# A conditioned linear layer and a recurrence on one core: b2 turned first, W2 in eight equal loads, the last piece in whole products, another split of the layer products

### What does this kernel compute?

```python
# x: (2, 1024, 256), cond: (2, 256), RANK = 8
def layer0(x, ada_emb, base_layer, w1, b1, w2, b2, ln_g, ln_b):
    b, t, d = x.shape
    ae = layernorm(ada_emb, ln_g, ln_b)
    h = gelu(ae @ w1 + b1)                       # (2, 256)
    xw = h @ w2 + b2                             # w2: 256 x 4096
    x_a, x_b = split(xw, 2, axis=-1)             # each reshaped to (2, 256, 8)
    layer = base_layer[None] + einsum('bdr,bkr->bdk', x_a, x_b)
    return x + einsum('btc,bco->bto', x, layer)

def layer1(x, h0, Wx, Wh, b):                    # 1024 steps in sequence
    step: next_h = tanh(prev_h @ Wh + x_t @ Wx + b)
    return all next_h

x = x + layer0(x, cond, ...)
x = x + layer1(x, cond, ...)
```

### What was edited?

Four things are changed. b2 is loaded third, ahead of W2, and the program for TensorE turns it, and places a part of the zeros, ahead of the transposes for the layer norm; the remaining zeros stand ahead of the product with w1, and VectorE copies b2 to its place ahead of the first low part. W2 comes in eight loads of 1024 columns (512 KB) where it came in seven of 512, 1024 and 256 KB. The last piece is still split by ScalarE and VectorE in two halves, but TensorE waits for both halves and multiplies the piece whole, with 16 products where it took 16 for each half. In half A the products with the layer go behind the steps 9 to 13 in shares of 8, 5, 5, 7 and 7.

```diff
@@ -118,7 +118,7 @@
 
 
         s_cond, s_vec, s_w1, s_b2, s_base = sem("s_cond"), sem("s_vec"), sem("s_w1"), sem("s_b2"), sem("s_base")
-        s_w2 = [sem(f"s_w2_{n}") for n in range(7)]
+        s_w2 = [sem(f"s_w2_{n}") for n in range(4 * NM)]
         s_wh, s_wx, s_b, s_bw = sem("s_wh"), sem("s_wx"), sem("s_b"), sem("s_bw")
 
         s_ident = sem("s_ident")
@@ -161,6 +161,7 @@
         s_fill = sem("s_fill")
         s_b2turn, s_b2seed = sem("s_b2turn"), sem("s_b2seed")
         s_xhi0, s_yhi0, s_ylo0, s_yrest = sem("s_xhi0"), sem("s_yhi0"), sem("s_ylo0"), sem("s_yrest")
+        s_zero = sem("s_zero")
         s_laysum, s_mark, s_basein = sem("s_laysum"), sem("s_mark"), sem("s_basein")
         s_seed = [sem("s_seed0"), sem("s_seed1")]
 
@@ -179,17 +180,12 @@
 
 
 
-        W2_LOADS = [(0, 0, P), (1, 0, P), (0, P, 3 * P), (1, P, 3 * P), (0, 3 * P, 4 * P),
-                    (1, 3 * P, 3 * P + P // 2), (1, 3 * P + P // 2, 4 * P)]
-
-        W2_PIECES = [(0, 0, 0, P), (1, 0, 1, P), (2, 1, 0, P), (2, 2, 0, P), (3, 1, 1, P), (3, 2, 1, P), (4, 3, 0, P),
-                     (5, 3, 1, P // 2), (6, 3, 1, P)]
-
-        def piece(n):
-
-            load, q, k, end = W2_PIECES[n]
-            d = slice(end - P // 2 if n >= 7 else 0, end)
-            return load, q, k, d, slice((q * P + d.start) * RANK, (q * P + d.stop) * RANK)
+        W2_PIECES = [(q, k) for q in range(4) for k in range(NM)]
+
+        W2_PARTS = [(q, k, 0, P) for q, k in W2_PIECES[:-1]] + [(3, 1, 0, P // 2), (3, 1, P // 2, P)]
+
+        def columns(q, d0=0, d1=P):
+            return slice((q * P + d0) * RANK, (q * P + d1) * RANK)
 
         x_rows = x.rearrange("b t (m p) -> t m b p", p=P)
         out_rows = out.rearrange("b t (m p) -> t m b p", p=P)
@@ -212,6 +208,8 @@
 
         TILES = [(mo, ki) for mo in range(NM) for ki in range(NM)]
 
+        LAYER_SHARE = (0, 8, 13, 18, 25, 32)
+
         FILL, FIRST_FILL, LAYERS, SEED = 2, 6, 8, 10
 
         def z_cols(half, u):
@@ -224,18 +222,17 @@
         def _(sync):
 
             def load_w2(n):
-                k, d0, d1 = W2_LOADS[n]
-                part = slice(d0 * RANK, d1 * RANK)
-                sync.dma_start(w2_f[:, k, part], w2[k * P:(k + 1) * P, part]).then_inc(s_w2[n], 16)
+                q, k = W2_PIECES[n]
+                sync.dma_start(w2_f[:, k, columns(q)], w2[k * P:(k + 1) * P, columns(q)]).then_inc(s_w2[n], 16)
 
             sync.dma_start(cond_r[:, :], cond).then_inc(s_cond, 16)
             sync.dma_start(vec_r[2 * NM:3 * NM, :], b1.rearrange("(m p) -> m p", p=P)).then_inc(s_vec, 16)
+            sync.dma_start(b2_q[:, :], b2.rearrange("(q n) -> q n", q=4)).then_inc(s_b2, 16)
             load_w2(0)
             sync.dma_start(w1_f[:, :, :], w1.rearrange("(k p) n -> p k n", p=P)).then_inc(s_w1, 16)
-            sync.dma_start(b2_q[:, :], b2.rearrange("(q n) -> q n", q=4)).then_inc(s_b2, 16)
-            for n in range(1, len(W2_LOADS)):
+            for n in range(1, len(W2_PIECES)):
                 load_w2(n)
-                if n == 2:
+                if n == 3:
                     sync.dma_start(x_in[:, :], x_rows[0:BLOCK]).then_inc(s_xload, 16)
             sync.dma_start(base_f[:, :, :], base.rearrange("(k p) n -> p k n", p=P)).then_inc(s_base, 16)
             sync.dma_start(wh_f[:, :, :], wh.rearrange("(k p) n -> p k n", p=P)).then_inc(s_wh, 16)
@@ -400,7 +397,8 @@
                         if u == LAYERS + 1:
                             take(pe, s_xsplit, 1)
                         if LAYERS < u <= LAYERS + 5:
-                            product = layer_products(share(LAYER, 7, u - LAYERS - 1))
+                            begin, end = LAYER_SHARE[u - LAYERS - 1:u - LAYERS + 1]
+                            product = layer_products(LAYER[begin:end])
                         if u == LAYERS + 5:
                             product.then_inc(s_ymm, 1)
 
@@ -409,6 +407,16 @@
             pe.wait_ge(s_cond, 16)
             for k in range(NM):
                 nc.tensor.transpose(p_w[:, k * NB:(k + 1) * NB], cond_r[:, k * P:(k + 1) * P], ident[0:NB, 0:NB])
+            pe.wait_ge(s_zero, 1)
+            pe.wait_ge(s_b2, 16)
+            for r in range(RANK):
+                nc.tensor.transpose(acc[1][:, 64 + 4 * r:64 + 4 * (r + 1)],
+                                    b2_q[:, :].rearrange("q (p r) -> q r p", r=RANK)[:, r, :], ident[0:4, 0:4])
+            pe.wait_ge(s_ones, 3)
+            zeros = ab_st[:, :].rearrange("p q b s r -> p (q b s r)")
+            for k in range(NM):
+                nc.tensor.matmul(pre[B][:, 0, k * D:(k + 1) * D], ident16[:, :], zeros, start=k == 0,
+                                 stop=True, skip_group_check=True)
             pe.wait_ge(s_vec, 48)
             nc.tensor.transpose(p_w[:, 64:64 + 3 * NM], vec_r[:, :], ident[0:3 * NM, 0:3 * NM]).then_inc(s_turn0, 1)
             pe.wait_ge(s_norm, 1)
@@ -418,6 +426,12 @@
             last.then_inc(s_turn0, 1)
 
             pe.wait_ge(s_ae, 1)
+            nc.tensor.matmul(acc[0][:, 64:64 + P], ident16[:, :], zeros[:, 0:P],
+                             start=True, stop=True, skip_group_check=True).then_inc(s_b2turn, 1)
+            for k in range(NM):
+                marked = nc.tensor.matmul(pre[B][:, 1, k * D:(k + 1) * D], ident16[:, :], zeros, start=k == 0,
+                                          stop=True, skip_group_check=True)
+            marked.then_inc(s_mark, 1)
             pe.wait_ge(s_w1, 16)
             for mo in range(NM):
                 for k in range(NM):
@@ -426,33 +440,17 @@
             last.then_inc(s_hmm, 1)
 
 
-            pe.wait_ge(s_ones, 3)
-            zeros = ab_st[:, :].rearrange("p q b s r -> p (q b s r)")
-            for bb in range(NB):
-                for k in range(NM):
-                    marked = nc.tensor.matmul(pre[B][:, bb, k * D:(k + 1) * D], ident16[:, :], zeros, start=k == 0,
-                                              stop=True, skip_group_check=True)
-            marked.then_inc(s_mark, 1)
-            pe.wait_ge(s_b2, 16)
-            for r in range(RANK):
-                nc.tensor.transpose(acc[1][:, 64 + 4 * r:64 + 4 * (r + 1)],
-                                    b2_q[:, :].rearrange("q (p r) -> q r p", r=RANK)[:, r, :], ident[0:4, 0:4])
-            nc.tensor.matmul(acc[0][:, 64:64 + P], ident16[:, :], zeros[:, 0:P],
-                             start=True, stop=True, skip_group_check=True).then_inc(s_b2turn, 1)
-
-
             pe.wait_ge(s_hid, 1)
             pe.wait_ge(s_b2seed, 1)
-            for n in range(len(W2_PIECES)):
-                _, q, k, d, part = piece(n)
+            for n, (q, k) in enumerate(W2_PIECES):
                 if n == 2:
                     turn_x()
                 for pw, ready in ((0, s_w2hi), (1, s_w2lo)):
-                    pe.wait_ge(ready, n + 1)
+                    pe.wait_ge(ready, n + 1 if n < len(W2_PIECES) - 1 else len(W2_PARTS))
                     for r in range(RANK):
                         c = 64 + (q * RANK + r) * 2 * NB
-                        w = w2_s[:, pw, k, part].rearrange("p (d r) -> p r d", r=RANK)
-                        last = nc.tensor.matmul(acc[0][d, c:c + 2 * NB], w[:, r, :],
+                        w = w2_s[:, pw, k, columns(q)].rearrange("p (d r) -> p r d", r=RANK)
+                        last = nc.tensor.matmul(acc[0][:, c:c + 2 * NB], w[:, r, :],
                                                 hid_s[:, k].rearrange("p s b -> p (s b)"),
                                                 start=False, stop=True, skip_group_check=True)
             last.then_inc(s_abcol, 1)
@@ -598,8 +596,9 @@
             nc.scalar.activation(warm[:, :], veps[:, :], ACT.Gelu)
 
             def w2_high(n):
-                load, q, k, d, part = piece(n)
-                act.wait_ge(s_w2[load], 16)
+                q, k, d0, d1 = W2_PARTS[n]
+                part = columns(q, d0, d1)
+                act.wait_ge(s_w2[min(n, len(W2_PIECES) - 1)], 16)
                 nc.scalar.copy(w2_s[:, 0, k, part], w2_f[:, k, part]).then_inc(s_w2hi, 1)
 
             w2_high(0)
@@ -616,7 +615,7 @@
                                      src[:, :, :].rearrange("p k n -> p (k n)"), ACT.Copy,
                                      scale=SCALE).then_inc(s_hi, 1)
 
-            for n in range(1, len(W2_PIECES)):
+            for n in range(1, len(W2_PARTS)):
                 w2_high(n)
                 if n == 5:
                     act.wait_ge(s_xturn, 1)
@@ -781,7 +780,7 @@
                 dve.wait_ge(s_link, count[0])
 
 
-            nc.vector.memset(acc[1][0:NB * 4 * RANK, 0:NB * BLOCK], 0.0)
+            nc.vector.memset(acc[1][0:NB * 4 * RANK, 0:NB * BLOCK], 0.0).then_inc(s_zero, 1)
             dve.wait_ge(s_cond, 16)
             linked(nc.vector.bn_stats(stats[:, :], cond_r[:, :]))
             linked(nc.vector.bn_aggr(mv[:, :], stats[:, :]))
@@ -807,17 +806,18 @@
             last.then_inc(s_ae, 1)
 
             def w2_low(n):
-                load, q, k, d, part = piece(n)
```

(4 more changed lines are left out.)

### What did one profiled run look like?

The page is one execution under the profiler, slowest core; times in us unless marked ns, Lnnn a source line. Parts: engine busy times, 40 slices in busy tenths (PEclk is TensorE's granted clock), DMA queues, the critical chain, the costliest instruction groups (busy, mean ns, idle before and its releaser), DMA issues.

```text
span 761.5 us, 46019 instructions
## 1 busy us (share of the span) xinstructions
PE 694.1 (91%) x18824; PEld 627.9 (82%) x18824; DVE 281.7 (37%) x1546; ACT 500.6 (66%) x5151; POOL 6.2 (1%) x18
## 2 busy tenths in 40 slices
PE   6999999999999999999999999999999999999997
PEld 5888888888888888888888888888888888888886
DVE  6533333333333333333333333333333333333332
ACT  6666666666666666666666666666666666666665
POOL 3000000000000000000000000000000000000000
DMA  8000000000000000000000000000000000000000
GB/s 284 7 8 8 11 11 9 11 7 9 11 11 9 11 8 8 11 11 9 11 9 7 11 11 9 11 9 7 11 11 9 11 10 7 10 11 9 7 8 6
DMA packets 12118, 12.38 MB, mean 16 GB/s; under 512 B 1785, under 2 KB 11012, under 8 KB 11656
## 3 DMA queue, kind: packets, MB, share of 16 engines
q1 hardware_dynamic: 11840, 9.46, 4.1%
q0 software_dynamic: 64, 0.00, 0.0%
q10 hardware_dynamic: 8, 0.00, 0.0%
HBM read 7.36 MB, written 2.10 MB: 12 GB/s over the span
## 4 chain that ended last, share of the span: by engine, by line
PE 76%; ACT 19%; issue 2%; DMA 1%; DVE 1%; SPq 0%
PE acc L350 49%; ACT h_pre L544 19%; PE pre L350 15%; PE pre L323 4%; PE p_w L307 4%; PE p_w L302 2%; DMA w_f<-w_dram 1%; PE p_w L295 1%; PE pre L320 1%; PE acc L455 1%; DVE w_s L812 0%; SPq L229 0%; ACT w_s L603 0%; PE p_w L475 0%; ACT lay_s L558 0%
## 5 line engine op out<-in xcount | busy, mean ns | idle before, releaser
L350 PE MATMUL acc<-h_pre,wh_s 128*128 128x2 f16 x8184 | 379.5, 167 | 57.1 <-ACT h_pre L544 0.2
L544 ACT ACTIVATE h_pre<-pre 128x2 f16<-128x2 f32 x2046 | 240.6, 169 | 247.3 <-PE pre L350 245.1
L350 PEld LDWEIGHTS acc<-h_pre,wh_s 128*128 128x128 f16 x8184 | 296.2, 105 | 120.7 <-ACT h_pre L544 104.5
L713 DVE TENSOR_TENSOR h_lo<-p_f,h_pre 128x4 f16<-128x4 f32 x1024 | 166.1, 162 | 458.5 <-ACT p_f L550 453.6
L350 PE MATMUL pre<-h_rnd,wh_s 128*128 128x2 f16 x4088 | 273.9, 171 | 0.0
L350 PE MATMUL acc<-h_lo,wh_s 128*128 128x2 f16 x4092 | 257.3, 167 | 0.0
L350 PEld LDWEIGHTS pre<-h_rnd,wh_s 128*128 128x128 f16 x4088 | 191.5, 109 | 0.0
L350 PEld LDWEIGHTS acc<-h_lo,wh_s 128*128 128x128 f16 x4092 | 189.0, 106 | 0.1
L554 ACT ACTIVATE h_f<-acc 128x4 f32<-128x4 f32 x1023 | 185.4, 181 | 0.5 <-PE acc L350 0.5
L552 ACT ACTIVATE h_rnd<-acc 128x4 f16<-128x4 f32 x1021 | 172.5, 169 | 0.0
L550 ACT ACTIVATE p_f<-acc 128x4 f32<-128x4 f32 x1022 | 161.5, 158 | 0.0
(11 more groups left out here) (109 smaller groups left out, 156.8 us busy)
## 6 DMA issues: line engine op xcount, KB each, us to landing
w_f<-w_dram SPq DMA_DIRECT2D x2, 1024.0 KB, 9.1
x_in<-x_dram SPq DMA_DIRECT2D x32, 64.0 KB, 2.3
out_dram<-o_row SPq DMA_DIRECT2D x64, 32.0 KB, 1.9
w_f<-w_dram SPq DMA_DIRECT2D x3, 512.0 KB, 6.1
w_f<-w_dram SPq DMA_DIRECT2D x3, 256.0 KB, 10.0
base_f<-base_dram SPq DMA_DIRECT2D x1, 256.0 KB, 10.0
wh_f<-wh_dram SPq DMA_DIRECT2D x1, 256.0 KB, 10.1
wx_f<-wx_dram SPq DMA_DIRECT2D x1, 256.0 KB, 10.2
```

Source lines behind the costliest of these rows:

```text
L350: return nc.tensor.matmul(dst, wh_s[:, pw, ki, mo * P:(mo + 1) * P], h[:, par, ki, :], start=False, stop=True, skip_group_check=True)
L544: nc.scalar.activation(h_pre[:, n % 2, m, :], src, func, scale=scale).then_inc(s_hpre[(n // HALF) % 2], 1)
L713: nc.vector.tensor_sub(h_lo[:, par].rearrange("p m b -> p (m b)"), p_f[:, 0:COLS], h_pre[:, par].rearrange("p m b -> p (m b)")).then_inc(s ...
```

### How fast was the old version?

| | before |
|---|---|
| time, median of 3 runs | 763.08 us (762.8 to 763.83) |
| the profiled execution, its own time | 763.37 us |
| its span in the profile | 761.5 us |
| TensorE matmul busy | 694.1 us, 91% |
| TensorE weight loads busy | 627.9 us, 82% |
| ScalarE busy | 500.6 us, 66% |
| VectorE busy | 281.7 us, 37% |
| granted TensorE clock | 1.0 |
| chain that ended last, by engine | PE 76%, ACT 19%, issue 2%, DMA 1%, DVE 1% |

### Did it help?

The edit hardly moved the run time (-0.36%).

The changed kernel takes 760.56 us (760.21 to 761.53, 7 runs) where the kernel before, measured beside it, takes 763.43 us: the ratio is 0.9964, with a 95% interval of 0.9954 to 0.9973. It is faster by 0.36% by this ratio; the medians lie 2.9 us apart. The profiled execution took 760.7 us with a span of 758.9 us, 2.6 us less than the 761.5 before; the granted clock is 1.0 in both.

The account below looks back on a forecast made before the run. The start was taken as bound by the chain through the last W2 pieces, ending in TensorE's last 40 products. Start -2.8 us plus steps +0.6 gave -2.2: 760.8 us, between 759.4 and 762.2.

Parts of the forecast that it names:

- The tail of half products: End of the start: sixteen whole products taking 1.1 us replace 32 half products taking 3.6 us, so 2.5 us go on TensorE.
- VectorE takes over as the limit: Start: about 1.0 us of VectorE's base and wx work remains, so the reduction moves from 23.23 to about 20.4 us.
- ScalarE starts one cast earlier with single loads: Start: ScalarE begins the first of two pieces about 1.0 us earlier, bringing VectorE's last low part from 20.21 to about 19.4.
- The earlier turn of b2 is hidden behind the loads: Start: turning b2 earlier frees only time that is hidden behind the loads; no gain was counted for it.
- An eighth layer product finds no room in a step: Half A steps: an eighth product adds 0.02 to 0.03 us in each of 31 blocks, about +0.6 us.
- the smaller shares return nothing: Half A steps: the steps given fewer layer products win back no time against the eighth product's cost.
- The way to the other side: Smaller loads end later or b2's wait delays layer norm; no start gain, 0.05 us lost per block: 764.6 us; slower 0.05.
- the term of the steps: Half A of the blocks: the eighth product's cost with nothing returned by smaller shares, about +0.6 us.

### Why was the prediction right, and where it was not?

The main cause of the measured gain is that TensorE's last products of W2 are issued at full width. Before, the last piece was multiplied in two halves, by 32 products of 64 columns, and TensorE's last 40 products took 4.13 us, with VectorE idle for 2.02 us in front of the reduction that needs them. With whole products the last 24 take 1.85 us. This part alone, put into the kernel before, gave a ratio of 0.9975 (0.9965 to 0.9984) where the whole change gives 0.9964 (0.9954 to 0.9973); taken out of the changed kernel, it brought the 4.13 us back and left a ratio of 0.9993 (0.9984 to 1.0003).

**The tail of half products (predicted to give 2.5 us on TensorE): right.** It shrank by 4.13 - 1.85 = 2.28 us, and alone it brought the reduction 2.09 us nearer to the landing of the load with the sixth of the eight pieces of W2. The prediction priced a half product at 0.11 us and a whole one at 0.07, from one stretch of the trace each. The reason was then separated: with as many products as before, but all of full width, the last 40 took 2.57 us. So 1.56 us of the old tail came from the width of 64 columns, and 0.72 us from the doubled count, which by itself is 16 x 0.064 = 1.0 us but fills about 0.3 us that the 24 products spend waiting, mostly for VectorE's last low part. Which part of a narrow product is dear, its weight load or the product itself, was not separated.

**VectorE takes over as the limit, near 20.4 us: right.** The reduction starts at 20.62 us, directly behind VectorE's work on base and wx, with no idle time before it.

**ScalarE starts one cast earlier with single loads, and the last low part ends near 19.4 instead of 20.21 us: right in mechanism.** It ended at 19.70 us. The load with the sixth piece landed at 14.80 us in the profiled execution where it had landed at 14.24 before; counted from the landing, loads of equal size bring the reduction 1.07 us nearer (6.89 us with the loads of before in the changed kernel, 5.82 without). In the measured times this part can't be told apart from the spread: with the loads of before in the changed kernel the median was 761.35 us, and the intervals of the two ratios overlap.

**The earlier turn of b2 is hidden behind the loads: supported with the loads of before, not settled with equal loads.** With whole products and the loads of before, the first products of W2 started at 10.92 us with b2 turned late and at 9.53 with b2 turned early, but the way from the landing to the reduction was 6.90 and 6.89 us and the medians were 761.41 and 761.35 us (the two kernels differ in the split of the layer products as well, which changed nothing). With b2 put back in the changed kernel, the first products started 1.4 us later (11.02 against 9.60) and the last 24 took as long as with the whole change (1.86 against 1.85 us), which agrees. But the median was 761.15 us, 0.6 above that of the full change with overlapping intervals, and in the one trace taken a late load of wx, at 21.08 us, set the reduction.

**An eighth layer product finds no room in a step and costs 0.6 us in 31 blocks: wrong.** The step of the prediction that failed took the 0.25 us of the eight state products behind seven layer products for the least that they need. They need less: 0.23 us behind eight, and 0.19 behind ten. With shares of 10, 4, 4, 7 and 7 the span behind the reduction was 738.2 us, with 8, 5, 5, 7 and 7 and with 7, 7, 7, 7 and 4 it was 738.2 or 738.3. The new split does nothing to the time; the gain that it was thought to take back was never lost. That the smaller shares return nothing was right.

**The way to the other side: not seen.** The prediction feared that smaller loads end later or that the wait for b2 holds back the layer norm. The products with w1, which need the layer norm, started at 6.72 us after the change and at 6.51 before, in both kernels when the load of w1 had landed. The load with the sixth piece landed between 13.7 and 15.3 us in the five traces with equal loads and between 13.1 and 14.9 in the three with the loads of before, so whether the smaller loads land later stays open.

The sum was therefore short by the term of the steps. Predicted were -2.8 in the start and +0.6 in the steps, -2.2 in all; the traces show -2.6 (3.17 us gained from the landing on, 0.56 lost by a later landing) and 0.0, and the medians, each measured beside the other, -2.9. The time forecast from the earlier median, 760.8 us, is near the measured 760.56, and its range of 759.4 to 762.2 holds it. That it is so near is in part luck: the gain was forecast 0.7 us too small (2.2 against 2.9), and half of that was offset because the forecast started from 763.08 us, 0.35 below the 763.43 measured beside the changed kernel.

### What carries over to other kernels?

Price a product by its form from the trace, not by its share of the arithmetic: half the columns were dearer here than all of them (0.11 us a product against 0.064). Before an engine's stretch is called full, look at how long the same instructions take where they run closest together: here eight state products took 0.36 us by themselves and 0.19 behind ten others. The difference is room, and rearranging work within that room moved nothing here. Compare starts by distances from the landing of the load that they wait for, since that landing moved by up to 2.2 us between the traces here, where the whole effect is 2.9.

### What did the runs show of the hardware?

A weight load of 64 columns took longer than one of 128 from the same tile. The weight loads of line 455 before, by form (shapes, count, busy us, mean ns), from the start's first 28 us:

```profile
L455 PEld LDWEIGHTS acc<-hid_s,w_s 128*128 128x128 f16 x112 | 7.5, 167 | 1.9 <-DVE w_s L812 1.1 <-DVE hid_s L822 0.6
L455 PEld LDWEIGHTS acc<-hid_s,w_s 128*64 128x64 f16 x32 | 3.5, 215 | 0.0
```

215 ns against 167 ns, although it has half the columns. The loads overlap one another; by busy time it is 3.5 / 32 = 0.11 us each against 7.5 / 112 = 0.07. The Trainium skill, in "TensorE: Matmul & The Clock Gate", section "LDWEIGHTS (loading the stationary operand)", lets the time of a weight load grow with its columns; these rows show the contrary. The Trainium skill, on the same page in "Weight-path perf modes — Fast Weight Load (FWL) and DoubleRow", says that the fast weight load is on when the number of weights is 128 and the type is not FP32; the rows agree in direction, but no run here shows which mode a load was in.

The load with the sixth piece landed between 13.1 and 15.3 us in eight executions, one of each kernel. With a rest of 738.2 to 738.3 us behind the reduction in each of them, what differs between these spans arises in the start.
